# Key tiles 3 and 4 of each half summed by an adding DMA in an attention and FFN kernel

### What does this kernel compute?

```python
q = _split_head(hidden_state @ Wq.T + bq)
k = _split_head(hidden_state @ Wk.T + bk)
v = _split_head(hidden_state @ Wv.T + bv)
scores = jnp.einsum('bhqd,bhkd->bhqk', q, k) * scale
probs = jax.nn.softmax(scores, axis=-1)
out = jnp.einsum('bhqk,bhkd->bhqd', probs, v)
```

### Which lines change?

In all units but the last, GpSimd adds tiles 0, 1, 2, 5, 6 and 7 of each half. SyncE copies tile 3 into a new buffer, `acc_d`, and an adding DMA issued from GpSimd adds tile 4 to it, between the additions of tiles 2 and 5. TensorE multiplies `acc_d` and the accumulator by ones: two tiles where there were three. The sums move by one step, to 11 and to 3 of the next unit; the loads of the unit after next, which waited for two steps of the unit, wait for four. The buffer shares the place of the FFN's `on`, so the first outputs of the FFN wait for the last use of it, and two PSUM banks swap their uses in the FFN.

```diff
-LOAD_AFTER = 2
-BY_PE, BY_PE_LAST = (6, 7), (3, 5, 6, 7)
-BY_POOL, BY_POOL_LAST = (tuple(kt for kt in range(KT) if kt not in d) for d in (BY_PE, BY_PE_LAST))
-SUM0, SUM1 = 10, 2
+LOAD_AFTER = 4
+BY_DMA, BY_PE_LAST = (3, 4), (3, 5, 6, 7)
+BY_POOL, BY_POOL_LAST = (tuple(kt for kt in range(KT) if kt not in d) for d in (BY_DMA, BY_PE_LAST))
+SUM0, SUM0_LAST, SUM1 = 11, 10, 3
...
+            def begin_acc(u, r, h):
+                if h or exists(u - 1):
+                    sp.wait_ge(s_done, sum_use(u, 0) if h else sum_use(u - 1, 1))
+                else:
+                    sp.wait_ge(s_taken, score_use(u, BY_DMA[0], HG - 1))
+                sp.dma_start(acc_d[:, :], probs[:, (ESTEPS * r + KT * h + BY_DMA[0]) % SLOTS]).then_inc(acc_begun, DMA)
...
                     store_outputs(u - 1, 1)
+                    if not is_last(u):
+                        begin_acc(u, r, 0)
                     if exists(u + 2):
                         sp.wait_ge(pv_done, ESTEPS * u + LOAD_AFTER)
                         mx.load(sp, u + 2, (r + 2) % RING, qk_hi, qk_lo)
...
                 if exists(u + 1):
                     mx.place_rows(sp, u + 1, (r + 1) % RING)
                 store_sums(u, 0)
+                if not is_last(u):
+                    begin_acc(u, r, 1)
...
+            def end_acc(u, r, h):
+                pool.wait_ge(acc_begun, DMA * (2 * u + h + 1))
+                pool.wait_ge(s_taken, score_use(u, KT * h + BY_DMA[1], HG - 1))
+                pool.sem_inc(acc_ready, 1)
+                pool.dma_start(acc_d[:, :], probs[:, (ESTEPS * r + KT * h + BY_DMA[1]) % SLOTS],
+                               accum_op=ALU.add).then_inc(acc_ended, DMA)
...
                         s = KT * h + kt
+                        if kt == BY_DMA[-1] + 1 and not is_last(u):
+                            end_acc(u, r, h)
                         pool.wait_ge(s_taken, score_use(u, s, HG - 1))
...
-                alone = [] if is_last(u) else [probs[:, (ESTEPS * r + KT * h + kt) % SLOTS] for kt in BY_PE]
+                alone = [] if is_last(u) else [acc_d]
+                if not is_last(u):
+                    pe.wait_ge(acc_ended, DMA * (2 * u + h + 1))
```

More of the change, by code:

```diff
@@ L475 @@
 SBANKS = 3
-LOAD_AFTER = 2
-BY_PE, BY_PE_LAST = (6, 7), (3, 5, 6, 7)
-BY_POOL, BY_POOL_LAST = (tuple(kt for kt in range(KT) if kt not in d) for d in (BY_PE, BY_PE_LAST))
+LOAD_AFTER = 4
+BY_DMA, BY_PE_LAST = (3, 4), (3, 5, 6, 7)
+BY_POOL, BY_POOL_LAST = (tuple(kt for kt in range(KT) if kt not in d) for d in (BY_DMA, BY_PE_LAST))
 LAST = UNITS - 1
-SUM0, SUM1 = 10, 2
+SUM0, SUM0_LAST, SUM1 = 11, 10, 3
+assert BY_DMA[0] <= SUM1 and KT + BY_DMA[0] <= SUM0
 EARLY = 12
@@ L500, in score_use @@
     first = isinstance(u, int) and u == 0
-    return SUSES * u + HG * s + h + (1 if first or (s, h) > (SUM1 + 1, 1) else 0) + (1 if (s, h) > (SUM0 + 1, 3 if is_last(u) else 1) else 0)
+    return SUSES * u + HG * s + h + (1 if first or (s, h) > (SUM1 + 1, 1) else 0) + (1 if (s, h) > ((SUM0_LAST + 1, 3) if is_last(u) else (SUM0 + 1, 1)) else 0)
 def sum_use(u, h):
-    return SUSES * u + HG * (SUM0 + 1) + (5 if is_last(u) else 3) if h == 0 else SUSES * (u + 1) + (0 if is_last(u) else HG * (SUM1 + 1) + 2)
+    return SUSES * u + (HG * (SUM0_LAST + 1) + 5 if is_last(u) else HG * (SUM0 + 1) + 3) if h == 0 else SUSES * (u + 1) + (0 if is_last(u) else HG * (SUM1 + 1) + 2)
 def is_last(u):
@@ L758, in attention_and_ffn @@
         on = sb("f_on", [P, Q, KC, P])
+        at["on"] = nc.sbuf_base - 4 * Q * KC * P
+        acc_d = placed("on", "a_acc_d", [HG, QH])
         y = placed("acc0", "f_y", [Q, D])
@@ L767, in attention_and_ffn @@
         last_rec_c = placed("slot1", "f_rec_c", [RC])
-        py = [pe_s[:, 0], pe_s[:, 2]]
-        pf = [pe_s[:, 1], po[:, :]]
+        py = [pe_s[:, 0], pe_s[:, 1]]
+        pf = [pe_s[:, 2], po[:, :]]
         ones_set = sem("a_ones_set")
@@ L776, in attention_and_ffn @@
         tile_summed = sem("a_tile_summed")
+        acc_begun = sem("a_acc_begun")
+        acc_ready = sem("a_acc_ready")
+        acc_ended = sem("a_acc_ended")
         po_taken = sem("a_po_taken")
@@ L810, in sum_bank @@
         def sum_bank(u, h):
-            return pe_s[:, h if is_last(u) else sum_use(1, h) % SBANKS]
+            return pe_s[:, h + 1 if is_last(u) else sum_use(1, h) % SBANKS]
         def maxima_tiles(u, s):
@@ L923, in slot_free @@
                         act.wait_ge(tile_summed, summed_last(old_h, old_kt))
-                    elif not is_last(old_u) and old_kt in BY_PE:
-                        act.wait_ge(s_done, sum_use(old_u, old_h))
+                    elif not is_last(old_u) and old_kt in BY_DMA:
+                        act.wait_ge(acc_begun if old_kt == BY_DMA[0] else acc_ended, DMA * (2 * old_u + old_h + 1))
                     else:
@@ L956, in unit @@
                             sums(u - 1, 1)
-                        if h == (3 if is_last(u) else 1) and s == SUM0 + 1:
+                        if (s, h) == ((SUM0_LAST + 1, 3) if is_last(u) else (SUM0 + 1, 1)):
                             sums(u, 0)
@@ L987, in unit @@
                         ffn.split_weights(dve)
+                        dve.wait_ge(s_done, sum_use(u - 1, 1))
                         ffn.first_outputs(dve, on, o_hi)
@@ L1085, in unit @@
                         sum_tile_last(r, s)
-                        if s == SUM0:
+                        if s == SUM0_LAST:
                             sums(u, r, 0)
```

### Where does the old version spend its time?

One profiled execution on the slowest core, in us unless ns is written; L12 is line 12 of the kernel. 1 busy time (PEld: TensorE's weight loads), 2 busy tenths in 40 slices (PEclk: granted clock), 3 DMA queues, 4 the chain that ended last, 5 costly groups with the idle time before them and its releaser, 6 DMA issues.

```text
span 1472.2 us, 24444 instructions
## 1 busy us (share of the span) xinstructions
PE 1433.2 (97%) x7600; PEld 885.3 (60%) x7600; DVE 977.2 (66%) x1588; ACT 795.7 (54%) x1444; POOL 933.6 (63%) x386
## 2 busy tenths in 40 slices
PE   6999999989999999999999999999999989999996
PEld 5887888854444554544444544454544358888885
DVE  5534434767776776776776776776776647888885
ACT  5323222115666666666666676666666744444443
POOL 0000000007888888878878878878878757888884
PEclk9999999989999999999999999999999999999999
DMA  7476454742314414404404404404400423444441
GB/s 280 166 199 250 178 178 149 200 142 63 82 39 115 90 37 109 97 30 109 110 17 109 109 22 105 110 29 96 110 17 9 154 74 88 139 118 141 118 118 44
DMA packets 116329, 160.06 MB, mean 109 GB/s; under 512 B 15236, under 2 KB 66052, under 8 KB 116228
## 3 DMA queue, kind: packets, MB, share of 16 engines
q1 hardware_dynamic: 116232, 158.79, 38.7%
HBM read 98.92 MB, written 59.24 MB: 107 GB/s over the span
## 4 chain that ended last, share of the span: by engine, by line
PE 74%; DVE 1%; issue 1%; ACT 1%; POOL 0%; DMA 0%; POOLq 0%; DVEq 0%
PE a_s L1004 18%; PE a_o L1014 17%; PE m_pm L593 15%; PE a_s L77 9%; PE a_o L77 4%; PE a_s L1036 4%; PE m_pm L77 3%; PE a_s L1040 2%; PE m_pm L1004 1%; PE m_pm L1529 1%; DVE m_nmax L608 1%; PE a_s L1023 0%; ACT a_probs L932 0%; PE m_pm L1551 0%; DMA a_vs<-v_d 0%
## 5 line engine op out<-in xcount | busy, mean ns | idle before, releaser
L608 DVE TENSOR_REDUCE m_nmax<-m_pm 128x1 f32<-128x1024 f32 x512 | 602.7, 1217 | 236.3 <-PE m_pm L593 234.1
L932 ACT ACTIVATE a_probs<-a_s 128x512 f32<-128x512 f32 x960 | 524.1, 598 | 194.9 <-PE a_s L1004 176.9
L907 POOL TENSOR_TENSOR a_acc_p<-a_acc_p,a_probs 128x2048 f32<-128x2048 f32 x124 | 573.6, 4626 | 12.4 <-ACT a_probs L932 1.0
L1004 PE MATMUL a_s<-m_q,m_k 98*128 98x512 f32 x960 | 368.2, 425 | 6.0 <-DVE a_ones L990 4.3
L593 PE MATMUL m_pm<-m_k,m_q 96*128 96x512 f32 x1024 | 325.2, 400 | 3.1 <-DVE m_nmax L608 3.1
L1004 PEld LDWEIGHTS a_s<-m_q,m_k 98*128 98x128 f32 x960 | 181.1, 189 | 241.6 <-ACT a_probs L932 178.3
L907 POOL TENSOR_TENSOR a_acc_p<-a_probs 128x2048 f32<-128x2048 f32 x32 | 147.2, 4602 | 220.7 <-ACT a_probs L932 220.7
L1014 PE MATMUL a_o<-a_probs,a_vs 128*32 128x512 f32 x2048 | 273.6, 606 | 0.7 <-ACT a_probs L932 0.7
L593 PEld LDWEIGHTS m_pm<-m_k,m_q 96*128 96x128 f32 x1024 | 192.0, 190 | 44.3 <-DVE m_nmax L608 6.6
L241 POOL TENSOR_TENSOR q_rstd<-q_veps,q_mhalf 128x4 f32<-128x4 f32 x8 | 8.1, 1015 | 227.8 <-DVE q_veps L316 227.8
L77 PE MATMUL q_pp<-q_xT_hi,q_w_hi 128*128 128x512 f32 x256 | 104.0, 406 | 1.4 <-DVE q_xT_lo L324 1.4
(11 more groups left out here) (136 smaller groups left out, 1901.1 us busy)
## 6 DMA issues: line engine op xcount, KB each, us to landing
qk_hi<-q_o_hi SPq DMA_DIRECT2D x64, 256.0 KB, 2.3
qk_lo<-q_o_lo SPq DMA_DIRECT2D x64, 256.0 KB, 2.5
m_q<-qk_hi SPq DMA_DIRECT2D x32, 512.0 KB, 6.5
m_k<-qk_hi SPq DMA_DIRECT2D x32, 512.0 KB, 13.7
v_d<-q_o_v SPq DMA_DIRECT2D x32, 256.0 KB, 2.3
m_q<-qk_lo SPq DMA_DIRECT2D x16, 512.0 KB, 8.8
m_k<-qk_lo SPq DMA_DIRECT2D x16, 512.0 KB, 13.0
a_vs<-v_d SPq DMA_DIRECT2D x16, 512.0 KB, 15.1
```

Of the source, the lines that this page charges most:

```text
L608: self.nc.vector.tensor_reduce(self.nmax[:, r, m:m + 1], self.pm[:, m % 2], AX.X, ALU.max, negate=True).then_inc(self.taken[m % 2], 1)
L907: nc.gpsimd.tensor_tensor(acc_p[:, h], before, probs[:, (ESTEPS * r + s) % SLOTS], ALU.add).then_inc(padd_done, 1)
L932: nc.scalar.activation(probs[:, (ESTEPS * r + s) % SLOTS, h], score_bank(u, s, h), ACT.Exp, scale=SCALE).then_inc(s_taken, 1)
L1004: nc.tensor.matmul(score_bank(u, s, h), mx.k[r][0:STACK, h, kt * P:(kt + 1) * P], mx.q[r][0:STACK, h, half * QH:(half + 1) * QH], start=Tr ...
```

### How fast was the old version?

| | before |
|---|---|
| median of 3 runs | 1477.56 us (1473.82 to 1479.09) |
| profiled execution | 1474.01 us, span 1472.2 us |
| mean granted TensorE clock | 0.994 |
| TensorE matmul busy | 1433.2 us (97%) |
| VectorE busy | 977.2 us (66%) |
| ScalarE busy | 795.7 us (54%) |
| GpSimd busy | 933.6 us (63%) |
| GpSimd additions | 573.6 us in 124, 147.2 us in 32 |
| direct sums of exponentials on TensorE (L1036) | 57.0 us in 480 records |
| DMA share, SyncE's queue | 38.7% of 16 engines |

### What happened to the run time?

Slower: a run takes 5.6% more time than it did.

The kernel went from 1477.64 us to 1558.62 us (1556.07 to 1559.64, 4 runs): 5.6% slower, ratio 1.0556 with a 95% interval of 1.0535 to 1.0577. The prediction was 1468 us.

The account below looks back on a forecast made before the run. TensorE was taken to bound attention: 0.86 us less in each of 30 sums, 25.8 us at most; waits on the new chain leave about 14 us over 14 units, with one 5 us wait in unit 14. Forecast 1468 us, range 1453 to 1492.

Parts of the forecast that it names:

- The step that failed: First half of each unit: the adding DMA shares queues with the loads, has some 15 us to land; little cost expected.
- the way to a slower kernel: Copying or issuing takes 3 us longer, or the adding DMA lands late: about 55.9 us a unit, kernel some 1500 us.
- the forecast 52.7 to 54.2: Time of a unit in us: 51.7 plus an estimated 1 to 2.5 for issuing the adding DMA; before, 54.4.
- The loop through the second half: Chain from first-half sum through SyncE's copy, DMA issue and three GpSimd additions to the next sum: 51.7 us plus the issue.
- The gain expected, 14 us over the loop: Middle of about 3 to 24 us gained over 14 units, from one tile less in each sum.
- one such wait, of 5 us, in unit 14: Unit 14's steps 12 to 15 have no maxima, so its last sum comes before its chain and waits about 5 us.
- Traffic by itself: Rival theory of the experiments, not in the prediction: additional DMA traffic itself slows engines or clock; no chance given.

### Why was the prediction wrong?

The main cause of the loss: in the first half of each unit the adding DMA reads the exponentials of key tile 4 for about 14 us, because it runs beside the 3.5 MB of loads for the unit after next, and until it is through, tile 10 cannot be written into the same one of six slots. In the unit that was read ScalarE stopped for 4.7 us, TensorE for 3.1 us, and TensorE then worked 6.4 us at 0.51 of its clock. That made the stretch from a unit's second sum to the next unit's first 32.4 us on average in place of 27.1, in 13 units, some 70 us of the 82. With the adding DMA reading a constant in place of tile 4, at the same 14 us, the stretch fell to 26.2 us and the kernel to 1502.7 us. With the loads cut to an eighth, the DMA landed in 7.0 us and the kernel took 1478.5 us, the time before (ratio 1.0009, 0.9993 to 1.0026).

Point by point:

- *The step that failed: "The first half's adding DMA shares the queues with the loads, but has some 15 us to land; I expect little of it."* The sharing was seen, the deadline was the wrong one. The prediction does not say where the 15 us end; they fit the sum that reads the result, which with the loads cut to an eighth began 16.4 us after the issue. The DMA also has a source, and the slot of tile 4 is wanted by tile 10: ScalarE was ready for it at 777.3 us, 9.1 us after the issue at 768.2. Alone the DMA needs some 7 us and fits; beside the loads it needs 13.6 and does not. The changed kernel's own code has this wait: ScalarE waits for `acc_ended`, the adding DMA's count, before it writes over tile 4.
- *The price of a late landing.* A late adding DMA was named as the way to a slower kernel and priced at 55.9 us a unit (3 us on the forecast 52.7 to 54.2 would be 55.7 to 57.2). A steady unit took 59.9. The price left out that TensorE comes back from a stop at half its clock: the stops were 3.7 us on average over units 1 to 12, and the stretch was 6.2 us longer than the 26.2 it took without them. The Trainium skill, page "TensorE: Matmul & The Clock Gate", section "Part 1: The HAM clock gate", says that the array's clock gate has two states, 1.2 and 2.4 GHz; the trace agrees, with 1.00 before the stop and 0.51, the lower level, for the 6.4 us after it.
- *The loop through the second half was about right.* It was the loop from a sum over SyncE's copy, GpSimd's issue and three late additions to the next sum. Predicted were a copy of 4.2 us, 1 to 2.5 us for the issue, for which no row stood, 13.8 us of additions and a unit of 52.7 to 54.2. The copy took 4.67, the issue held GpSimd for 0.6 (its record is 0.88), the additions 14.2, and the sum waited 0.34 us for them. With the loads cut to an eighth, where the stop is gone and this loop stays, a unit took 53.7 us.
- *The gain expected, 14 us over the loop, is not there even without the stop.* With the loads cut to an eighth each steady unit gained 0.8 us, and more was lost once: unit 12, the last of the loop, took 7.4 us longer between its sums, and unit 14 7.3 us longer, as ScalarE waited 8.2 us for the slot of tile 12. The prediction had one such wait, of 5 us, in unit 14, for the sum rather than for the slot. In unit 12 TensorE stopped for 3.81 us with nothing shown to wait for and then worked 9.3 us at 0.50 of its clock; the change itself has such a stop there, of 4.08 us, the kernel before none. The cause of this stop stays open; the profile shows a transfer on the instruction queue (0.02 MB) during it, which no run tested.
- *Traffic by itself is not the main cause.* The change moves 62 MB more (222.51 in place of 160.06); with the constant as source they moved too, the stretch in question had no stop, and 27 us of the loss stayed.
- *What lay behind the stop.* Of the 27 us that stayed with the constant as source, the trace shows a second wait, of TensorE for the row maxima, 17.0 us in all: the small store of the row sums is queued behind the loads, the reciprocals wait for it on VectorE, and the row maxima behind them come late. That this accounts for the stretch's 29.1 us in place of 27.4 was read from the trace and not tried.

On the sharing: the Trainium skill, page "DMA: Bandwidth & Descriptors", section "Queues, rings and completion order", says that each DMA engine takes turns between the queues that have work for it, a packet at a time. By that a DMA on GpSimd's queue shares the engines with the loads rather than wait for their end, and both take longer. The trace agrees: the adding DMA took 7.1 us alone and 13.6 beside the loads, and the last of the seven loads 19.7 us to landing (median) in place of 15.1 before. A copy put behind the loads on their own queue landed after 12.1 us, against 5.6 ahead of them.

### What carries over to other kernels?

An asynchronous transfer has two deadlines: when its result is read, and when its source is wanted for something else. With a rotating buffer the second can come first: here 9 us after the issue, against some 16 for the result. Before work moves to a DMA, list each wait on the slots that it reads, and take its landing time from a stretch with the same traffic beside it: the 7 us of a quiet stretch were 14 beside the loads. On an engine that is busy without a gap, price a stop with the low clock after it.

### What did the runs show of the hardware?

- An adding DMA of 1 MB within the on-chip buffer landed in 7.0 to 7.3 us, a plain copy of the same size in 4.5 to 5.0, with little traffic beside them; beside 3.5 MB of loads the adding DMA took 13.6 to 15.7.
- Issuing the adding DMA held GpSimd for only 0.6 us (0.88 us in its record) of the 7 to 14 us to landing. The Trainium skill, page "Perfetto Trace Analysis", section "DMA Instruction — SWDGE (GPSIMD)", says that such a record ends with the last descriptor written, not with the data moved; the trace agrees as far as the data go: a record of 0.88 us stood against 7.1 us to landing.
- A stop of 3.1 us on TensorE was followed by 6.4 us at a granted clock of 0.51, one of 4.3 us by 6.1 us at 0.50, and one of 3.9 us by only 3.6 us at 0.53.
